# Moving the weight conversions between pipeline steps, and two small operations between VectorE and GpSimd

### Which function is being tuned?

```python
def xattn(xn, ctx):                       # per tile
    p = softmax(theta(ctx)^T @ phi(xn))   # 256 x 256, latent 64
    t = p @ g(xn)
    h = relu((t - mean(t)) * rsqrt(var(t) + eps) * gamma + beta)
    return out_w @ h + out_b + ctx
x = x + xattn(layernorm(x), ctx)
xt = layernorm(x)
scores = softmax(xt @ Wg.T)               # then top 2 of 4 groups, top 4 experts
y = sum over the chosen e of scores[e] * (silu(xt @ W1[e].T) * (xt @ W3[e].T)) @ W2[e].T
z = (silu(xt @ Ws1.T) * (xt @ Ws3.T)) @ Ws2.T
out = x + y + z
```

### Which lines change?

The hardware loop is written out, so that each step is placed on its own. Tables say which weight unit is converted in which step. Steps 9, 10, 13, 14 and 17 convert none on DVE; steps 4, 5, 6, 12 and 16 convert two, the second at the end of DVE's step. On ACT a unit of the first table is converted at the end of the step before, a unit of the second near the start of the same step. GpSimd goes on adding the context and making the second norm's low half in steps 8, 9 and 10, and DVE takes both over from step 11. The two waits that guard this hand-over move with it. One wait in `latent_all` is stated for the tiles that need it, now that the tile is a number.

```diff
+        SEND_AT = 11
+        LOW1 = {3: 0, 4: 1, 5: 3, 6: 5, 7: 7, 8: 8, 11: 9, 12: 10, 15: 12, 16: 13}
+        LOW2 = {4: 2, 5: 4, 6: 6, 12: 11, 16: 14, B + 2: 15}
+        HIGH1 = {s: LOW2[s] for s in LOW2 if s < B + 2}
+        HIGH2 = {s - 1: LOW1[s] for s in LOW1} | {B + 1: 15, B + 2: NU - 2, B + 3: NU - 1}
...
-            with eng.Fori(FIRST, B - 3, 4) as i:
-                for v in range(4):
-                    step(i + v, v)
-            for s in range(B, steps):
+            for s in range(FIRST, steps):
                 step(s, s % 4)
...
                 tile(s, v, 2, exps)
                 if not isinstance(s, int) or s < B + 4:
                     group(s, v, 9, route_exp)
+                if s in HIGH1:
+                    weights_high(HIGH1[s], HIGH1[s])
...
                 tile(s, v, 0, normalise)
-                tile(s, v, 2, weights_high, count=NU)
+                if s in HIGH2:
+                    weights_high(HIGH2[s], HIGH2[s])
...
-                if u == 3 and (not isinstance(b, int) or b == B - 1):
+                if u == 3 and b >= 7:
                     dve.wait_ge(S["pre_mm"], b - 3)
...
-                if not isinstance(s, int) or s >= FIRST:
+                if s >= SEND_AT:
                     tile(s, v, lag, part)
...
+                if s == SEND_AT:
+                    dve.wait_ge(S["xc_ready"], SEND_AT - 2)
+                    dve.wait_ge(S["lo_ready"], SEND_AT - 5)
...
-                if not ending:
-                    tile(s, v, 3, weights_low, count=NU)
+                if s in LOW1:
+                    weights_low(LOW1[s], LOW1[s])
...
-                if ending:
-                    tile(s, v, 3, weights_low, count=NU - 2)
+                if s in LOW2:
+                    weights_low(LOW2[s], LOW2[s])
...
-                    if n == FIRST - 1:
-                        dve.wait_ge(S["xc_ready"], FIRST - 2)
-                        dve.wait_ge(S["lo_ready"], FIRST - 5)
...
-                if s < FIRST:
+                if s < SEND_AT:
                     tile(s, v, 5, low)
...
-                if s < FIRST:
+                if s < SEND_AT:
                     tile(s, v, 2, add_context)
```

### What does the profiler show before the change?

The page is one execution under the profiler, slowest core; times in us unless marked ns, Lnnn a source line. Parts: engine busy times, 40 slices in busy tenths (PEclk is TensorE's granted clock), DMA queues, the critical chain, the costliest instruction groups (busy, mean ns, idle before and its releaser), DMA issues.

```text
span 371.0 us, 9442 instructions
## 1 busy us (share of the span) xinstructions
PE 317.4 (86%) x2654; PEld 242.3 (65%) x2655; DVE 252.0 (68%) x946; ACT 191.4 (52%) x473; POOL 188.3 (51%) x223
## 2 busy tenths in 40 slices
PE   0587999997999999976687699999999887899986
PEld 0266677776777777755566376767777664567675
DVE  3566786799677998898578277656666544556693
ACT  0476675561666556651230266666767554567600
POOL 0554332111355556753874777567656554455560
PEclk9988698996899899996868599999999999999999
DMA  8913222220233334441523999999998765789986
GB/s 276 365 65 95 80 99 68 69 65 7 96 122 123 123 80 136 130 147 67 186 105 96 255 247 180 191 246 188 175 159 147 139 116 119 163 181 349 351 264 226
DMA packets 82596, 58.36 MB, mean 157 GB/s; under 512 B 59002, under 2 KB 76029, under 8 KB 82560
## 3 DMA queue, kind: packets, MB, share of 16 engines
q1 hardware_dynamic: 62976, 38.81, 40.2%
q0 software_dynamic: 6912, 17.84, 16.0%
q10 hardware_dynamic: 12672, 1.27, 4.6%
HBM read 24.97 MB, written 24.53 MB: 133 GB/s over the span
## 4 chain that ended last, share of the span: by engine, by line
SPq 23%; PE 13%; issue 9%; DVE 7%; DMA 3%; POOL 3%; ACT 1%; DVEq 0%; ACTq 0%
SPq L445 18%; PE banks L814 4%; DMA ctx_all<-slot_rows 3%; PE bank L832 3%; POOL slot_rows L1539 2%; SPq L375 2%; SPq L459 2%; PE bank L920 2%; PE banks L920 1%; PE bank L814 1%; PE banks L759 1%; DVE x_all L1484 1%; SPq L402 1%; DVE w L1077 1%; POOL rs L1526 1%
## 5 line engine op out<-in xcount | busy, mean ns | idle before, releaser
L1592 POOL DMA_INDIRECT ranked<-wst,ctx_all x80 | 80.6, 1008 | 56.2 <-issue 23.7
L1539 POOL DMA_INDIRECT slot_rows<-rows_all,slot_k x64 | 66.8, 1044 | 21.3 <-issue 17.1
L814 PE MATMUL banks<-w,ctx_all 128*128 x324 | 59.4, 323 | 6.4 <-DMA ctx_all<-slot_rows 4.3
L832 PE MATMUL bank<-w,hT 128*128 (+1 forms) x400 | 56.7, 273 | 0.2 <-ACT wst L623 0.2
L814 PEld LDWEIGHTS banks<-w,ctx_all 128*128 128x128 f16 x324 | 31.4, 100 | 23.6 <-DMA ctx_all<-slot_rows 6.7
L623 ACT ACTIVATE wst<-bank,ctx_all 128x256 f32<-128x256 f32 x80 | 37.8, 473 | 14.3 <-PE bank L832 8.3
L759 PE MATMUL banks<-xT_all,w 128*118 128x128 f16 (+1 forms) x576 | 44.3, 248 | 0.0
L759 PEld LDWEIGHTS banks<-xT_all,w 128*118 128x118 f16 x576 | 42.9, 160 | 0.5 <-DVE ctx_all L1233 0.4
L1313 DVE TENSOR_TENSOR hh<-hid,hh 128x48 f16<-128x48 f32 x80 | 16.8, 210 | 32.1 <-ACT hh L593 29.5
L832 PEld LDWEIGHTS bank<-w,hT 128*128 128x128 f16 (+1 forms) x400 | 35.7, 98 | 3.2 <-DVE hT L1449 0.4
L593 ACT ACTIVATE hh<-hid 128x176 f16<-128x176 f32 x80 | 27.9, 349 | 16.9 <-DVE hid L1309 15.4
(11 more groups left out here) (183 smaller groups left out, 669.7 us busy)
## 6 DMA issues: line engine op xcount, KB each, us to landing
wst<-w_dram SPq DMA_DIRECT2D x18, 608.0 KB, 3.9
w<-ranked SPq DMA_DIRECT2D x16, 512.0 KB, 8.7
x_all<-x_dram SPq DMA_DIRECT2D x4, 512.0 KB, 8.0
ctx_all<-ctx_dram SPq DMA_DIRECT2D x1, 1536.0 KB, 11.1
slot_rows<-pad_rows SPq DMA_DIRECT2D x9, 144.0 KB
ctx_all<-slot_rows ACTq DMA_DIRECT2D x80, 1.0 KB
ranked<-wst,ctx_all POOLq DMA_INDIRECT x80
ctx_all<-slot_rows SPq DMA_TRANSPOSE x72
```

Source lines behind the costliest of these rows:

```text
L814: i = mm(U[j][:, 0:UP1], xt(2 * part + k), up_at(wcol, k, wpart), start=k == 0 and (wpart, part) == (0, 0), stop=k == 1 and wpart == 1)
L832: i = mm(y[:, 0:T], hT[0:rows, j, k * P:(k + 1) * P], down_at(wcol, rows, col), start=start and n == 0, stop=stop and n == len(DOWN) - 1)
L1539: G.indirect_dma_start(scatter_rows, bass.IndirectOffsetOnAxis(ap=slot_k[:, b * TOPK + k:b * TOPK + k + 1], axis=0), rows32[:, b * ROW32:( ...
L1592: G.indirect_dma_start(ranked, bass.IndirectOffsetOnAxis(ap=pair(m)[1], axis=0), y_sb[:, m % YB, :], None, bounds_check=(TOPK + 1) * TOKEN ...
```

### What were the times without the change?

| | before |
|---|---|
| time, median of 3 runs | 375.91 us (373.99 to 375.94) |
| the profiled execution | 372.84 us, span 371.0 us |
| PE busy | 317.4 us (86%) |
| DVE busy | 252.0 us (68%) |
| ACT busy | 191.4 us (52%) |
| POOL busy | 188.3 us (51%) |

### What did the forecast say?

First stage paced by PE in ordinary steps, by DVE in routing steps; its end sets when scattering and expert tiles begin. 6 - 1.4 - 1.5 = about 3 us off, so 372.8 us, between 368.5 and 377.0 us.

### Did it help?

Change in run time: +3.0%.

The changed kernel takes 382.05 us (median of 10 runs, 378.5 to 384.04); the kernel before, timed beside it, 375.37 us (10 runs, 368.14 to 377.29). The ratio is 1.0297, with a 95% interval of 1.0202 to 1.0392: about 3% slower, where 372.8 us was forecast.

A forecast was written before the change was run, and what follows sets the result against it.

The forecast's parts named there:

- the charges together: First stage: added costs of 1.4 us for second conversions in steps 12 and 16, about 1.5 us in steps 4 to 6.
- the gain term: Five routing steps, first stage: relieving DVE saves at most 8.8 us, about two thirds counted, 6 us.
- two thirds of 1.7 us: Steps 9 and 10: both moved operations off DVE add 1.7 us to the possible saving, counted at about two thirds.
- a step that the forecast counted as nothing: The hardware loop written out: counted as no gain or loss.
- I charge 0.7 us each: Steps 12 and 16: a second 1.42 us conversion meets DVE with under 2 us room in 10; 1.4 us lost.
- the room of 3 us in 10 in steps 4 to 6: Steps 4 to 6: DVE has 3 us spare in 10; the charge there, about 1.5 us, was for buffer turnaround.
- 0.5 us a step for the buffers: Steps 4 to 6: two staging buffers turn once a step, loads take 3.9 us, ACT may wait; about 1.5 us lost.
- The strongest way to the other side: Steps 4 to 6: load waits delay each softmax 2 us or more, 379 us; slower by over 0.5% had chance 0.18.

### Why was the prediction wrong: the gain was there, but the conversions' new places cost far more than their charge?

**The main cause.** The change made the kernel slower (382.05 against 375.37 us, ratio 1.0297, 1.0202 to 1.0392) because the conversions that it took out of the routing steps were put where two other things run ahead of the critical chain: the reload of two staging buffers, and DVE's work at the end of a step. The larger part seems to lie early: with the double conversions of steps 4 to 6 undone, and three units back in steps 9, 10 and 14, the kernel took 373.37 us, ratio 1.0019 (0.9964 to 1.0074), though those of steps 12 and 16 stayed; with those of steps 12 and 16 undone instead it took 378.03 us, ratio 1.0104 (1.0034 to 1.0174). By medians beside 373.16 us of the kernel before, three differences, which add up to the whole by construction, divide it by mechanism:

| kernel | median, us | part |
|---|---|---|
| before | 373.16 | |
| routing steps cleared, the five second conversions not done, third staging buffer | 369.3 | clearing: -3.9 |
| the same, with the five second conversions done | 376.17 | second conversions: +6.9 |
| the change as it is, with two staging buffers | 380.77 | waits for the loads: +4.6 |

Two of these medians are of four runs that spread over 8 us, so I estimate each part as uncertain by some 3 us. By the ratios (0.9796, 1.0058, and 1.0297 of the first comparison) the parts are -2.0%, +2.6% and +2.4%. With the ratio of the changed kernel measured a second time (1.0103, resting on two of four runs) the last part is only +0.5%; three of those four runs lie within the 378.5 to 384.04 us of the first comparison. That the charges together were far too small is shown, as the kernel got slower though clearing the routing steps makes it faster; how they divide is not. Writing out the loop alone changed nothing (1.0004, 0.996 to 1.0049).

**Right in kind, its size open: the gain term.** The forecast counted 6 us for relieving DVE in five routing steps. With nothing paid for it, that measured 3.9 us by medians and 7.6 us by the ratio. That DVE bounds such a step was right for step 9: from its row maximum, which DVE takes once in each step, to that of step 10 took 10.13 to 10.15 us in five kernels that convert nothing there, and 11.42 to 11.58 us in three that do. For steps 13 and 14 no such gain shows: from the row maximum of step 13 to that of step 15 took 22.68 us in the kernel that clears them and pays nothing, against 21.67 us before and 23.16 us with only the loop written out. Of the 6 us, two thirds of 1.7 us were for the context addition and the low half moved to GpSimd; where only these were taken from DVE, step 9 got no shorter (11.58 us). And of the 5.0 us that the changed kernel won between the row maxima of steps 8 and 12, 2.9 came in the run where only the loop was written out, a step that the forecast counted as nothing; elsewhere in the stage that run lost them again.

**Wrong: "I charge 0.7 us each" for the second conversions of steps 12 and 16, and the room of 3 us in 10 in steps 4 to 6.** This is the step that failed: what the change adds was priced at 2.9 us in all, and by medians measured 6.9 us for the second conversions and 4.6 us for the buffers. Room was read from DVE's busy share over 10 us. But the second conversion was put at the end of DVE's step, right ahead of the statistics (`tmv`) that PE's queue waits for at the start of the next. At the start of step 13 PE stood for 2.00 us instead of 0.31. It did so in all four profiles of kernels with that placement (2.00 to 2.01 us), and for 0.19 to 0.31 us in the four others; at step 17, behind the second conversion of step 16, it was 1.54 to 1.55 us against 0.20 to 0.42. At step 13 the difference is 1.41 us for the conversion, and nearly 0.5 us because DVE's next operation took 0.89 us instead of 0.42. In the early steps the stalls are smaller: with the third buffer and both conversions PE stood 0.79 us at step 6 and 0.63 us at step 7 for the same mean, and with the second ones left out not at all. The five conversions, 7.1 us of DVE work and about 6 us of ACT's, cost 6.9 us of the kernel's time by medians; which of the two engines' shares costs more was not separated. DVE's idle time lay elsewhere in the step: in step 12 of the changed kernel DVE stood still for 1.27, 0.53 and 1.20 us, the last two for ACT, and came to the second conversion only after that.

**Wrong in size: 0.5 us a step for the buffers.** The forecast saw that two buffers must turn round once a step and that ACT may wait ahead of a softmax. ACT's waits for loads were 4.6 us in the profile, of which 2.50 us at one place; a third buffer took them all away, and 4.6 us by the medians (0.5 to 2.4% by the ratios). That the two figures of 4.6 us agree proves nothing: of the waits in the trace only the first made a softmax late, by 1.3 us, and without them steps 5 to 8 took 29.74 us against 31.09. The strongest way to the other side (waits that each hold up a softmax by 2 us or more, 6 us or more lost early, only 3 us given back, 379 us) had the place of the larger loss right, and had been given too small a chance; its mechanism is a part of that loss, and the second conversions are another.

**Left out: the clock.** The forecast priced delays by their length. In the changed kernel the granted clock stayed at 0.50 from 36 to 56 us, in the kernel before from 36 to 44 us, and 36 matmuls of the shared expert took 4.05 us in the one and 2.17 us in the other. But the kernel with only the loop written out stayed at 0.50 from 36 to 52 us, with none of ACT's waits, so they do not explain the whole stretch. Nor does a stall always bring the clock down: after the 2.0 us at step 13 it was 0.50 in three profiles and stayed at 1.00 in the fourth, where the next 36 matmuls took 2.17 us. 0.50 and 1.00 are the levels of 1.2 and 2.4 GHz. The Trainium skill, "TensorE: Matmul & The Clock Gate", section "HAM oscillation — how this bites in real kernels", describes a kernel that waits for DMA between short bursts of matmuls and then starts each burst at half clock. The trace agrees in part: half clock goes with ACT's waits for the loads here, of up to 2.50 us, but the clock had fallen before the first of them. How much of the 7 us is the clock's and how much is the waits themselves was not separated: no run kept the clock up while the waits stayed.

**Open: the late half alone.** With the double conversions of steps 12 and 16 undone, steps 12 to 17 took 51.89 us instead of 56.32, and the kernel 378.03 us (1.0104, 1.0034 to 1.0174). But the same late schedule with a third buffer took 53.60 us there, and 51.39 us with the early part undone. The stall of about 2.0 us in PE at step 13 is in all four profiles with that placement, and what follows it depends on whether the clock then falls; so its price differs from run to run, between nothing and some 4 us. No run put only the moved operations back on DVE; they stay on GpSimd in the run that lost nothing (1.0019), so they are no large part of the loss.

### What carries over to other kernels?

Idle time in a busy share is room only where no other engine is waiting for what comes next; before work is moved into a step, look at which instruction of the next step is released by the end of this one, here the `tmv` that heads PE's queue. Before doubling the use of a double buffer, add up its turn (convert high, convert low, load 4 us) against the length of a step and ask which queue stands still if the load is late; an in-order queue carries the wait to work that has nothing to do with it. And where TensorE's clock is at times at half, allow for a stall of 2 us costing more than its length. A single trace says little about the cost of one stretch: the same code took 26.90 and 28.29 us.

### What did the runs show of the hardware that was not expected?

- DVE's subtraction of two 128x256 operands (`rows_all<-xn,rows_all`) takes 0.41 to 0.42 us in the changed kernel everywhere but at 119.84 us, where it takes 0.89 us; POOL's subtraction (`xn<-xn`), begun at 119.50 us, takes 0.95 us instead of 0.67 at the same time. All four profiles with a second conversion ahead of that point show 0.89 or 0.90 us there. GpSimd's own low half in steps 4 to 6 took 1.72 to 1.93 us instead of 0.67 where it met a second conversion on DVE: at 46.35 us, beside the conversion from 46.34 to 47.74 us, 1.93 us. The Trainium skill, "SBUF — State Buffer", section "SBUF: two separate sides", says that DVE and GpSimd share one pair of ports by a lock that is held for a whole instruction, also for a DVE operation with two inputs in SBUF; the overlaps and the lengths here agree. The POOL lines:

```profile
46.35 1.93 POOL L1541 TENSOR_TENSOR rows_all<-xn,rows_all 128x256 f16<-128x256 f32 x1 [2.83 <-ACT rows_all L542]
...
119.50 0.95 POOL L1537 TENSOR_TENSOR xn<-xn 128x256 f16<-128x256 f32 x1 [4.00 <-ACT xn L555]
```

- PE's clock stayed at 0.50 for 20 us in which PE counted as busy for 4.00 of 4 us in four windows out of five, with 15 to 39 matmuls in each of the five. "Busy" alone does not tell whether the clock is about to rise.
- Writing out a loop of four steps took 1.8 us off the step in which it had turned round (9.21 instead of 11.00 us between row maxima; 9.19 to 9.21 us in all seven written-out kernels) and left the kernel's time as it was (1.0004).
